# Product keys' preparation with the pair chain first, and the gated attention's opening in another order

### What is the reference?

```python
x = x + _L0_xattn_ref(_layernorm(x), ctx_1024, ...)      # chunked attention
x = x + _L0_ffn_ref(_layernorm(x), gamma, beta, w_q, keys, key_in, key_out)
x = x + _L1_attn_ref(_layernorm(x), ...)                 # gated attention

def _L0_ffn_ref(inputs, gamma, beta, w_q, keys, key_in, key_out):
    x = inputs.reshape(b * n, d)
    mu = jnp.mean(x, axis=0)                              # over ALL tokens
    var = jnp.mean(jnp.square(x - mu), axis=0)
    xn = (x - mu) * jax.lax.rsqrt(var + BN_EPS) * gamma + beta
    q = (xn @ w_q.T).reshape(b, n, 2, h, kd).transpose(2, 0, 1, 3, 4)
    sim = jnp.einsum('pbnhd,hkpd->pbnhk', q, keys)
    s, i = jax.lax.top_k(sim, k)                          # k = 8, 8 heads, 64 keys
    all_scores = (sx[..., :, None] + sy[..., None, :]).reshape(b, n, h, k * k)
    scores, pk = jax.lax.top_k(all_scores, k)
    o = jnp.einsum('bnd,bnhkd->bnhk', inputs, key_in[idx])
    o = gelu(o) * softmax(scores)
    return jnp.einsum('bnhk,bnhkd->bnd', o, key_out[idx])
```

### Which lines change?

The change does six things.

- A class `TokenNorms` takes the token statistics of pairs 0 to 6 inside the last two rounds of the chunked attention, and the reciprocal roots of the first ten tiles at its end; the preparation does the rest.
- In the preparation, the chain of pairs comes first, with half a `fused` product behind each pair's turn; VectorE copies the keys and three of the eight pairs. The 16 `key_in` jobs come behind the pairs: seven ahead of the first similarities, nine behind them. The remainders of the last nine are GpSimd's, from a second copy (`in_whole`).
- The first 128 tokens' similarities, choice and weights move from the opening of the main loop to the end of the preparation; the functions `choose` and `weigh` are the same and now stand ahead of it.
- In the main loop, ScalarE rounds the first pair ahead of its batch norm, TensorE waits for the remainder only at the third step, and the second half of `key_out` is loaded behind the second pair.
- The gated weights' seven turns stand at the outputs' steps 13 to 22 and no longer 9 to 21.
- The gated attention's opening makes the queries and keys of one tile before it waits for the widened gate weights, and VectorE prepares those before the remainder.

Several buffers become part of a shared area or are allocated earlier. The core of the diff:

```diff
@@ stage_chunked_attention, gpsimd
             ln.root(pool, 0)
+            next_given.norms.setup(pool)
...
                 ln.root(pool, i + 2)
+            next_given.norms.roots(pool, 0)
@@ stage_chunked_attention, vector
+            def token_statistics(i, turn, *pairs):
+                if isinstance(i, int) and i == turn:
+                    for pair in pairs:
+                        norms.statistics(dve, pair)
             for i, _ in pairs_by_two(dve):
                 ln.statistics(dve, i + 2)
+                token_statistics(i, PAIRS - 2, 0)
+                token_statistics(i, PAIRS - 1, 3, 4)
+                if isinstance(i, int) and i == PAIRS - 1:
+                    norms.variances(dve, 0)
                 shift(i, 1)
                 ln.apply(dve, i + 2)
                 normalise(i, 0)
+                token_statistics(i, PAIRS - 2, 1, 2)
+                token_statistics(i, PAIRS - 1, 5)
                 shift(i + 1, 0)
                 add_residual(i, 0)
                 normalise(i, 1)
+                token_statistics(i, PAIRS - 1, 6)
                 empty_values(i)
                 add_residual(i, 1)
+            norms.shifts(dve, 0)
@@ stage_gated_attention, tensor
             ring.wait_emptied(pe, -1, "xn")
+            produce(-1, "qk0", 1)
             pe.wait_ge(wide_ready, 1)
-            for name, par in (("qk0", 1), ("logits", 0), ("qk1", 1), ("turn_q", 0), ...
+            for name, par in (("logits", 0), ("qk1", 1), ("turn_q", 0), ...
@@ stage_gated_attention, vector
-            xn_remainder(1, -1, 1)
             dve.wait_ge(given.loaded, given.N_LOADS * 16)
             dve.tensor_copy(wg2_wide[:, :, :], ...)
...
+            xn_remainder(1, -1, 1)
             scale_heads(0, 0, 0)
@@ new
+class TokenNorms:
+    SPLIT = 10
...
+    def statistics(self, dve, i):
+        for tile in range(2 * i, 2 * i + 2):
+            self.last = dve.bn_stats(self.stats[:, tile, :], self.x[:, tile, :])
+    def variances(self, dve, part):
+        tiles = self.tiles(part)
+        self.links.link(dve, self.last)
+        dve.memset(self.spare[:, :], 0.0)
+        for tile in range(NB)[tiles]:
+            last = dve.bn_aggr(self.mv[:, tile, :], self.stats[:, tile, :])
+        self.links.link(dve, last)
+        dve.tensor_scalar(self.eps[:, tiles], self.mv[:, tiles, 1], LN_EPS, None, ALU.add).then_inc(self.var_ready, 1)
+    def roots(self, pool, part):
+        pool.wait_ge(self.var_ready, part + 1)
+        pool.tensor_tensor(self.rstd[:, tiles], self.eps[:, tiles], self.power[:, tiles], ALU.pow).then_inc(self.rstd_ready, 1)
+    def shifts(self, dve, part):
+        dve.wait_ge(self.rstd_ready, part + 1)
+        dve.scalar_tensor_tensor(self.shift_by[:, tiles], self.mv[:, tiles, 0], -1.0, self.rstd[:, tiles], ...)
@@ stage_product_keys, preparation
+            JOBS, BY_DVE = 16, range(WHOLE, WHOLE + 5)
+            VECTOR_COPIES = (1, 4, 6)
@@ gpsimd
+                norms.roots(pool, 1)
+                pool.iota(ints[:, :], ...).then_inc(iota_made, 1)
                 pool.wait_ge(bn_var_ready, 1)
...
+                pool.wait_ge(xb_high, 1)
+                pool.tensor_tensor(xb_first[1], xb, xb_first[0], ALU.subtract).then_inc(xb_low, 1)
+                for n in range(BY_DVE[-1] + 1, JOBS):
+                    pool.wait_ge(in_high, n - WHOLE + 1)
+                    pool.tensor_tensor(in_part(kiT[1], n), in_whole[n % 2], in_part(kiT[0], n), ALU.subtract).then_inc(in_low, 1)
@@ tensor
-                for n in range(WHOLE):
-                    turn_in(n)
-                pe.wait_ge(keys_copied, 2)
-                make_fused(0)
-                make_fused(1)
-                for i in range(PAIRS):
-                    for n in in_jobs(i):
-                        turn_in(n)
-                    if i < 2:
-                        make_fused(2 + i)
...
+                for i in range(PAIRS):
+                    turn_pair(i)
+                    if i == 0:
+                        pe.wait_ge(keys_copied, 2)
+                    make_fused(i // 2, i % 2)
+                for n in range(BY_DVE[-1] + 1):
+                    turn_in(n)
+                pe.wait_ge(xb_low, 1)
+                pe.wait_ge(fused_low, 4)
+                for ax in range(2):
+                    for k in range(KD):
+                        last = split_product(pe, first_sim[ax], [part[:, k, 0:P] for part in xb_first],
+                                             [part[:, k, ax * 512:(ax + 1) * 512] for part in fused], ...)
+                last.then_inc(sims_ready, 1)
+                for n in range(BY_DVE[-1] + 1, JOBS):
+                    turn_in(n)
@@ scalar
+                for i in range(PAIRS):
+                    apply(i)
+                    if i >= 1 and i - 1 not in VECTOR_COPIES:
+                        copy_pair(act, act.copy, i - 1)
+                    if i in (2, 4, 6):
+                        round_fused(i // 2 - 1)
+                copy_pair(act, act.copy, PAIRS - 1)
+                round_fused(3)
+                for n in range(WHOLE):
+                    round_in(n)
+                act.wait_ge(bn_ready, 1)
+                for k in range(KD):
+                    last = act.activation(xb[:, k, :], hT[:, k, 0:2 * P], ACT.Identity, ...)
+                xb_links.link(act, last)
+                act.copy(xb_first[0], xb).then_inc(xb_high, 1)
+                for n in range(WHOLE, JOBS):
+                    round_in(n)
+                exponential(act, 0)
@@ vector
+                norms.statistics(dve, PAIRS - 1)
+                norms.variances(dve, 1)
+                for n in range(2):
+                    dve.wait_ge(keys_turned, n + 1)
+                    dve.tensor_copy(keysT[...], key_bank[n][:, :]).then_inc(keys_copied, 1)
+                norms.shifts(dve, 1)
                 for i in range(PAIRS):
+                    if i in VECTOR_COPIES:
+                        copy_pair(dve, dve.tensor_copy, i)
+                    last = feature_statistics(i)
+                    if i in (1, 3, 5):
+                        fused_remainder(i // 2)
...
+                fused_remainder(3)
+                for n in BY_DVE:
+                    dve.wait_ge(in_high, n - WHOLE + 1)
+                    dve.tensor_tensor(in_part(kiT[1], n), in_bank[n % 2], in_part(kiT[0], n), ALU.subtract).then_inc(in_done[n % 2], 1)
+                dve.wait_ge(iota_made, 1)
+                first_links.link(dve, dve.tensor_copy(iota_half[:, :], ints[:, :]))
+                choose(dve, first_links, 0, first_sim, first=True)
+                weigh(dve, first_links, 0)
@@ stage_product_keys, main loop
-        JOBS_AT = tuple(range(9, 9 + 2 * JOBS, 2))
+        JOBS_AT = (13, 15, 17, 19, 20, 21, 22)
...
-            for step in range(4):
-                similarities(0, 0, step)
             for i in pairs_but_last(pe):
...
-                pe.wait_ge(h_low, i + 1)
                 for u in range(16):
+                    if rows_of(u) == 0:
+                        pe.wait_ge(h_low, i + 1)
                     activations(u)
...
-            batch_norm(act, 0)
-            round_pair(act, 0)
-            exponentials(0, 0)
+            act.wait_ge(h_loaded, 16)
+            round_pair(act, 0)
+            batch_norm(act, 0)
...
-            choose(first_links, 0, 0)
-            weigh(first_links, 0, 0)
```

More of the change, by code:

```diff
@@ L919, in stage_chunked_attention @@
         w_nat, bqk, bv, bo, ctx_sb = given.w_nat, given.bqk, given.bv, given.bo, given.ctx
+        inv_sum, taken = given.shared.take(0, (2, D))
+        attnT, taken = given.shared.take(taken, (2, KD, P))
         w_couples = s.sb("w_couples", [P, 2, D])
@@ L2077, in low_parts, with __init__ @@
             return (s.sb("kiT_low", [P, KD, cls.SPLIT, P], F32R), s.sb("fused_low", [P, KD, 2 * cls.H * cls.NK], F32R))
[L2079 removed]
+    TOP = 8
+    PICKS = H * TOP
+    def __init__(self, nc, ctx, signals, low_parts, x, gamma, beta, w_q, keys, key_in, key_out):
         self.gamma, self.beta, self.w_q, self.keys, self.key_in, self.key_out = gamma, beta, w_q, keys, key_in, key_out
@@ new lines, in stage_product_keys @@
+        sums, taken = shared.take(taken, (H, TOP, TOP))
+        codes, taken = shared.take(taken, (3, 2, PICKS))
+        best, taken = shared.take(taken, (2, H, TOP))
+        pick, taken = shared.take(taken, (H, TOP))
+        weight, taken = shared.take(taken, (H, TOP))
+        spare = norms.spare
+        h_loaded = s.sem("h_loaded")
+        sims_ready = s.sem("sims_ready")
+        sims_used = s.counting("sims_used", 1)
+        weight_in = s.sem("weight_in")
+        weight_exp = s.sem("weight_exp")
@@ new lines, in stage_product_keys, with choose @@
+        codes_ready = s.sem("codes_ready")
+        codes_turned = s.counting("codes_turned", 1)
+        def choose(dve, chain, n, sim_bank, first=False):
+            dve.wait_ge(sims_ready, n + 1)
+            dve.memset(spare[:, :], 0.0)
+            for ax in range(2):
```

(96 more changed lines are left out.)

275 lines of the change are left out of this document (112 added, 163 removed).

### What does the profiler show before the change?

The page is one execution under the profiler, slowest core; times in us unless marked ns, Lnnn a source line. Parts: engine busy times, 40 slices in busy tenths (PEclk is TensorE's granted clock), DMA queues, the critical chain, the costliest instruction groups (busy, mean ns, idle before and its releaser), DMA issues. The chain is left out here.

```text
span 1934.9 us, 44403 instructions
## 1 busy us (share of the span) xinstructions
PE 1807.5 (93%) x17091; PEld 1540.5 (80%) x17091; DVE 1334.9 (69%) x3641; ACT 658.5 (34%) x1523; POOL 266.6 (14%) x200
## 2 busy tenths in 40 slices
PE   5999999789877999999999889988999999999998
PEld 4888788567666888988888777767888888888887
DVE  4656664467658888988988848855766666666664
ACT  2444443244353112202321236645333323233332
POOL 3222333301010000000000058811000000000000
PEclk9999999799878999999999989998999999999999
DMA  4000000222033000000000130001121111112101
GB/s 164 2 1 0 0 0 1 49 58 56 20 81 62 7 0 5 5 5 0 5 5 0 37 87 2 1 26 24 26 32 16 30 19 22 27 16 33 16 1 44
DMA packets 139265, 47.73 MB, mean 25 GB/s; under 512 B 108178, under 2 KB 138418, under 8 KB 139186
## 3 DMA queue, kind: packets, MB, share of 16 engines
q1 hardware_dynamic: 139186, 46.66, 10.6%
HBM read 42.43 MB, written 4.19 MB: 24 GB/s over the span
## 5 line engine op out<-in xcount | busy, mean ns | idle before, releaser
L2988 ACT ACTIVATE m_silu<-m_gate 128x512 f32<-128x512 f32 x136 | 81.4, 599 | 379.7 <-PE m_gate L630 379.7
L3069 DVE TENSOR_TENSOR m_act_up<-m_silu,m_up 128x512 f32<-128x512 f32 x136 | 93.5, 688 | 168.7 <-PE m_up L630 125.3
L3053 DVE SCALAR_TENSOR_TENSOR g_x<-m_y,m_combine,g_x 128x256 f32<-128x256 f32 x272 | 118.9, 479 | 52.1 <-PE m_y L630 50.5
L246 ACT ACTIVATE a_prob<-a_score,a_neg_max 128x128 f32<-128x128 f32 x256 | 90.4, 365 | 162.6 <-DVE a_neg_max L236 162.6
L630 PE MATMUL f_act<-f_hT_pair_high,f_kiT_high 128*128 128x256 f32 x448 | 127.5, 285 | 0.3
L2564 PE MATMUL f_out<-f_ko,f_gel 128*128 128x256 f32 x512 | 123.7, 390 | 2.1 <-issue 1.4
L630 PE MATMUL f_act<-f_hT_pair_low,f_kiT_high 128*128 128x256 f32 x448 | 124.4, 278 | 0.0
L630 PE MATMUL f_act<-f_hT_pair_high,f_kiT_low 128*128 128x256 f32 x448 | 123.8, 276 | 0.0
L2625 ACT ACTIVATE f_gel<-f_act 128x512 f32<-128x512 f32 x128 | 76.6, 598 | 122.9 <-PE f_act L630 102.4
L2564 PE MATMUL f_turn<-f_ko,f_gel 128*128 128x256 f32 x512 | 112.1, 379 | 0.0
L2564 PEld LDWEIGHTS f_turn<-f_ko,f_gel 128*128 128x128 f32 x512 | 97.2, 190 | 13.2
(11 more groups left out here) (439 smaller groups left out, 5201.6 us busy)
## 6 DMA issues: line engine op xcount, KB each, us to landing
f_gel<-in_L_ffn_key_in SPq DMA_DIRECT2D x16, 256.0 KB, 4.5
f_ko<-in_L_ffn_key_out SPq DMA_DIRECT2D x2, 2048.0 KB, 19.3
g_shared<-in_ctx SPq DMA_DIRECT2D x8, 256.0 KB, 2.7
fp_wq_nat<-in_L_ffn_w_q SPq DMA_DIRECT2D x8, 256.0 KB, 3.1
h_kept<-fp_hT SPq DMA_DIRECT2D x8, 256.0 KB, 2.6
g_shared<-h_kept SPq DMA_DIRECT2D x8, 256.0 KB, 3.0
g_ctx_next<-in_ctx SPq DMA_DIRECT2D x8, 256.0 KB, 2.6
g_ctx_all<-in_ctx SPq DMA_DIRECT2D x1, 2048.0 KB, 9.9
```

The costliest lines, as they stand in the source:

```text
L246: last = act.activation(self.prob[:, u % 4, j, :], self.score_bank[u % 2][:, j // 2, (j % 2) * P:(j % 2 + 1) * P], ACT.Exp, bias=self.neg_ ...
L2988: act.activation(silu[:, m, :], gate_bank[m][:, :], ACT.Silu).then_inc(silu_ready[m].sem, 1)
L3053: last = dve.scalar_tensor_tensor(x[:, tile, :], y_bank[n][:, t * D:(t + 1) * D], weight, x[:, tile, :], ALU.mult, ALU.add)
L3069: dve.tensor_tensor(act_up[:, m, :], silu[:, m, :], up_bank[m][:, :], ALU.mult) \
```

### How long did it take before?

| what | value |
|---|---|
| time before, median of 3 runs | 1931.3 us (1929.0 to 1939.09) |
| the profiled execution's own time | 1936.66 us |
| its span | 1934.9 us |
| mean granted TensorE clock | 0.969 |
| TensorE matmul busy | 1807.5 us (93%) |
| VectorE busy | 1334.9 us (69%) |
| ScalarE busy | 658.5 us (34%) |
| GpSimd busy | 266.6 us (14%) |

### Did it help?

The edit hardly moved the run time (-0.26%).

The changed kernel takes 1930.83 us (median of 20 runs, 1922.12 to 1934.99). Twenty runs of the kernel before, timed beside it, gave 1935.36 us (1929.0 to 1940.43). The ratio is 0.9974 with a 95% interval of 0.9964 to 0.9985: some 5 us faster, 3 to 7 by the interval. Two things are to be kept apart here. The median of 20 runs of the kernel before is 4.1 us above the median of three from which the forecast started, and the gain is about half of the 9.5 us that were forecast.

What follows compares the result with a forecast made beforehand. TensorE was taken to bound the main loops, the change acting where it starves. 7 to 8.5 us from the preparation and about 1.8 from the gated attention made about 9.5 us: 1922 us, range 1914 to 1929.

Steps and rivals of the forecast that it cites:

- Statistics inside the earlier stage: Preparation's opening: most token statistics computed in the earlier stage, normalisation some 10.5 us sooner, batch-norm shift 12.5 us sooner.
- Choice and weighing still need 14.3 us: End of the preparation: unchanged length on VectorE, with nine remaining key-input jobs beneath and GpSimd taking their remainders.
- GpSimd's remainders beside a busy VectorE: Strongest way to slower: nine remainders take about 3 us each, the stage ends some 12 us later, kernel 1934 us.
- The stage ends near 582, the next opens near 583.3: From the preparation to the main loop: 10.3 us gained at this point.
- The first activations are now exposed: Main loop's opening: formerly hidden in the wait, now ahead of the codes, 3.62 us slow clock, about 1.9 fast.
- 7 to 8.5 were forecast: Gain in us left from the 10.3 us after the first activations' cost.
- The main loop: Taken as bound by TensorE; the change was to act where TensorE starves, and no gain or loss was counted here.
- The gated opening returns 1.8 us: Gated attention: queries and keys go ahead of a 2.17 us wait for widened gate weights, returning about 1.8 us.
- the weight turns nothing: Gated weights' later turns: avoid part of a 1.92 us wait but crowd the last ones, so nothing was counted.

### Why the gain was half of the prediction's

The forecast was 1922 us, 1914 to 1929; the time is 1930.83. Half of the miss is not about the change: the forecast subtracted 9.5 us from 1931.3, a median of three runs, and 20 runs of the same kernel give 1935.36. The other half is the gain, about 5 us in place of 9.5, and its main cause is two costs of the change that the forecast counted as nothing: VectorE's choice was held up by GpSimd's remainders, 3.6 us, and the moving operand of the activations (`hT_pair`) came to another place in memory, which cost 0.3 to 0.4 us in each of eight pairs, some 2.5 to 3 us. With the remainders cut to one column of 512 and the operand put back in its old place, the kernel took 1923.49 us beside 1934.72, which is 10.6 us by the ratio (interval 6.6 to 14.5); the choice took 14.3 us there and the loop 66.43 us per pair. The times alone don't tell the two costs apart: with the remainders cut alone it took 1925.6 us, with the operand put back alone 1925.43. Each is shown by its rows.

- *Statistics inside the earlier stage let the normalisation start at about 535, the shift come near 557.5, the first similarities end near 567.* Right, and a little better: 533.83, 555.99, and the choice begins at 565.70; 0.8 us of that is chance, by which the stage opened sooner in this execution.
- *Choice and weighing still need 14.3 us, with nine key-input jobs beneath them.* This is the step that failed. They take 17.9 us. While GpSimd works without a gap from 567.20 to 578.92, four short operations of VectorE last 4.94 us in place of 1.33; the operations behind its end take what they took before. With GpSimd's remainders cut to one column, the choice took 14.3 us again. The forecast did name GpSimd's remainders beside a busy VectorE as its danger, but on the wrong side: it feared 3 us for each remainder, which no row bears out (one of the same size took 1.26 us before), and the nine took 11.72 us, 1.30 each. It was VectorE that waited, and VectorE was on the path.
- The Trainium skill bears on this in its page "SBUF — State Buffer", section "Who interferes with whom": VectorE and GpSimd share one pair of ports, held for a whole instruction by whoever came first, and wanted by VectorE's operations with two operands in SBUF and by copies, casts and tensor-scalar operations in a two-port mode. The trace agrees by name: two TENSOR_TENSOR with both operands in SBUF, a TENSOR_SCALAR and a CAST (that these two ran in such a mode no row shows) were held up, none by more than one remainder's 1.30 us (the most is 1.03), and the MAX8 searches were not. It went the other way too where VectorE came first: one remainder of the nine took 1.68 us in place of 1.28.
- *The stage ends near 582, the next opens near 583.3.* The weights end at 583.64 and TensorE's next work starts at 585.16, 1.9 us late: the longer choice by 3.6 us, less the 1.3 us by which it began sooner than reckoned and half a microsecond saved at the barrier.
- *The first activations are now exposed, 1.9 to 3.6 us.* They are: eight in 3.78 us, at 0.50 of the clock, 1.2 GHz, after TensorE had stood idle for 8.92 us; the second eight, at a faster clock than before, gave 1.1 us back. So 6.05 us were gained at the first split activation in the two traces, of which 0.8 came from an earlier stage by chance; 7 to 8.5 were forecast (10.3 less 3.6 is 6.7 and not 7, so even its lower end was a little high).
- *The main loop* had no term, and this is the other step that failed. It lost 1.9 us in six pairs between the two traces, 66.71 us per pair against 66.39. It isn't its new order of waits: the kernel before, with nothing but the order of its buffers changed so that the operand lies in the new place, needs 66.79, and the kernel after, with the operand in the old place, 66.43. Buffers that had been allocated late had become early ones, and so the operand slid from byte 199712 to 203616. Nothing in the diff's instructions tells of that.
- *The gated opening returns 1.8 us, the weight turns nothing.* Right for the wait: the first queries and keys come 1.82 us further ahead (5.98 us, 4.16 at the stage's first turn). The opening returned more than that, as the slow clock lasted less long: from its first turn to the values it takes 16.9 us in two traces with the old order, at a granted clock of 0.77, and 13.5 to 14.4 in five with the new, at 0.89 to 0.94. The weight turns returned 0.7 us between the two traces and 0.4 us in the kernel before with the gated attention's parts of the change alone. That kernel took 1933.65 us beside 1936.13 (ratio 0.9991, 0.9975 to 1.0008); the trace shows the gain at these points, the time by itself doesn't.

So the sum by the two traces is 6.05 at the first split activation, less 0.8 of chance, less some 2.7 in the loop, and 0.7 and 1.8 more at the gated attention: 5.1 us, as the timed runs have it (5, between 3 and 7), with the clock's 1.1 us behind the opening on top in the profiled pair. That it meets the timed median so closely is partly luck, as the profiled pair is 8.2 us apart and the medians 4.5.

What stays open: the GpSimd cost seems more in the times than in the rows. Cutting GpSimd's remainders to one column moved the ratio from 0.9974 to 0.994, 6.6 us, where the choice became 3.6 us shorter. The intervals leave room for the other 3 us, and the granted clock may be what they are: it was 0.974 in the mean of those five runs and 0.970 in the mean of the changed kernel's twenty. Part of that is the stage itself (0.83 in place of 0.66 between 565 and 595 us in the traces, about 0.0026 over the whole span), mostly where TensorE turns key inputs off the path. The rest, some 0.002, goes with about 3 us among runs of one and the same kernel: of 33 of the kernel before, the five at 0.973 or more took 1929.7 to 1930.6 us, the eleven at 0.969 or less 1935.7 to 1939.5. That is an estimate and no run shows it; with five runs it can be chance. What in the operand's address makes its products slower is open as well.

### What carries over to other kernels?

Work that is moved to GpSimd "for free", beneath a chain on VectorE, isn't free if that chain has short operations with two operands in SBUF, casts or tensor-scalar operations: here four of them were held up by 0.7 to 1.0 us each beside GpSimd instructions of 1.30 us. Give GpSimd short instructions there, or none until the chain has ended, and count its instructions by what they do to VectorE and not by their own duration. When a change moves allocations, print the addresses of the operands of the inner loop before and after; compare the loop's period in the two traces first, as a small change of it times the pairs outweighs a microsecond won between stages. And a forecast of half a per cent needs a base from more than three runs, and an eye on the granted clock of each.

### What was not expected of the hardware?

- The pace of TensorE's matmuls depended on where their moving operand lay. With `hT_pair` at byte 203616 of the partition instead of 199712 and the same instructions, two of three products became 4 and 6 ns longer (278 to 282, 276 to 282 ns), and the loop 0.4 us per pair (66.39 to 66.79). Which property of the address matters, and whether the place of the stationary operand counts too, no run here tells; the weights lay in the same place in all of them.
- The delay between GpSimd and VectorE went both ways, but nearly all of it fell on VectorE: its operations of 0.2 to 0.7 us waited up to 1.03 us, four of them 3.6 us in sum. Of GpSimd's nine remainders eight took 1.27 to 1.28 us, as those of the same size in the main loop do (1.26 to 1.31), and one 1.68. With GpSimd's instructions at 0.19 us VectorE lost nothing, and one of those nine took 0.75 us beside a VectorE operation of 0.67.
- A wait of 2.17 us between stages went with a cost beyond itself: with it TensorE was granted 0.77 of its clock over the 30 us of the gated attention's opening (two traces), without it 0.89 to 0.94 (five traces), and the opening became 2.5 to 3.4 us shorter, some 1.8 of it the wait.
